# Products of zeros on TensorE in front of the scores of the first two batches

**Profile.** How to read it: one execution, slowest core, us unless ns; L and a number is a source line. 1 busy time by engine, 2 the same in 40 slices (tenths; PEclk the granted TensorE clock), 3 DMA queues, 4 the chain that set the end, 5 groups by cost and what they waited for, 6 DMA issues and landing times.

```text
span 482.0 us, 13833 instructions
## 1 busy us (share of the span) xinstructions
PE 420.1 (87%) x4848; PEld 293.9 (61%) x4848; DVE 341.1 (71%) x1179; ACT 287.3 (60%) x712; POOL 215.3 (45%) x275
## 2 busy tenths in 40 slices
PE   0467789999999999999999999888776899999991
PEld 0244457767677676676767767555555566767660
DVE  3834555988888888888888888776878666665750
ACT  0336457677785786866867768576433464645540
POOL 3024324433344232442334324322814778787864
PEclk9969799999999999999999999999988999999996
DMA  5345072572643525426245184666612799984323
GB/s 176 117 144 168 15 218 91 185 215 89 199 124 102 184 93 169 147 76 213 79 154 171 58 271 131 197 197 210 206 42 78 250 334 239 283 176 116 38 29 38
DMA packets 76790, 72.58 MB, mean 151 GB/s; under 512 B 6872, under 2 KB 68296, under 8 KB 76744
## 3 DMA queue, kind: packets, MB, share of 16 engines
q1 hardware_dynamic: 70600, 64.25, 42.5%
q0 software_dynamic: 6144, 7.73, 8.8%
HBM read 47.29 MB, written 26.38 MB: 153 GB/s over the span
## 4 chain that ended last, share of the span: by engine, by line
PE 74%; DVE 11%; issue 4%; DMA 3%; POOL 2%; ACT 2%; SPq 1%; POOLq 1%; DVEq 0%; ACTq 0%
PE bank L529 8%; PE bank L531 7%; PE bank L530 7%; PE bank L561 6%; PE bank L648 6%; PE bank L574 6%; PE bank L800 5%; PE bank L586 4%; PE bank L831 3%; PE bank L832 3%; PE bank L817 3%; PE bank L546 3%; PE bank L665 3%; PE bank L565 2%; PE bank L547 2%
## 5 line engine op out<-in xcount | busy, mean ns | idle before, releaser
L1057 POOL TENSOR_SCALAR_AFFINE_SELECT a_sq<-a_sq 128x512 f32<-128x512 f32 x128 | 81.2, 645 | 180.4 <-ACT a_sq L863 179.6
L863 ACT ACTIVATE a_sq<-bank 128x384 f32<-128x384 f32 x256 | 107.3, 511 | 16.4 <-PE bank L547 15.9
L529 PE MATMUL bank<-x_hi,w_hi 128*128 128x256 f16 x128 | 37.6, 294 | 6.3 <-DVE x_lo L1186 2.8
L561 PE MATMUL bank<-a_sq,v_w 128*32 128x256 f32 x512 | 40.9, 391 | 0.8 <-POOL a_sq L1057 0.7
L530 PE MATMUL bank<-x_hi,w_lo 128*128 128x256 f16 x128 | 37.5, 293 | 0.0
L531 PE MATMUL bank<-x_lo,w_hi 128*128 128x256 f16 x128 | 37.4, 292 | 0.0
L546 PE MATMUL bank<-q_st,k_st 64*128 64x128 f16 x256 | 26.0, 223 | 7.9 <-issue 3.1
L648 PE MATMUL bank<-wo_s,o_nt 128*128 128x256 f32 x128 | 31.9, 392 | 0.0
L547 PE MATMUL bank<-q_st,k_st 64*128 64x256 f16 x256 | 29.2, 274 | 0.0
L648 PEld LDWEIGHTS bank<-wo_s,o_nt 128*128 128x128 f32 x128 | 23.0, 189 | 8.5 <-issue 6.0
L1065 POOL TENSOR_TENSOR rs<-ve,mhalf 128x2 f32<-128x2 f32 x16 | 11.1, 695 | 38.0 <-DVE ve L1174 38.0
(11 more groups left out here) (296 smaller groups left out, 1364.1 us busy)
## 6 DMA issues: line engine op xcount, KB each, us to landing
k_stack_d<-k_hl SPq DMA_DIRECT2D x32, 256.0 KB, 2.5
q_st<-q_stack_d SPq DMA_DIRECT2D x32, 256.0 KB, 3.3
k_st<-k_stack_d SPq DMA_DIRECT2D x16, 512.0 KB, 4.7
w_gu<-in_wgu SPq DMA_DIRECT2D x16, 384.0 KB, 5.1
rows_d<-row SPq DMA_DIRECT2D x16, 320.0 KB, 2.9
x_all<-in_wgu SPq DMA_DIRECT2D x12, 384.0 KB, 5.1
x_all<-in_x SPq DMA_DIRECT2D x16, 256.0 KB, 4.6
q_stack_d<-q_hl SPq DMA_DIRECT2D x16, 256.0 KB, 2.1
```

The lines of the kernel that those rows point to most:

```text
L529: pe.matmul(o, w[0], xx[0], start=first, stop=False)
L561: pe.matmul(O_BANK[32 * j:32 * j + 32, c:c + 256], v_w[p][:, 0, h, :], a_sq[:, h % 8, 128:384], start=True, stop=False, tile_position=(0, ...
L863: sq = act.activation(a_sq[:, h % 8, :], S_BANK[h % 4][:, 0:384], ACT.Square)
L1057: m = pool.affine_select(out=a, in_=a, pattern=[[0, 2], [0, 2], [1, P]], compare_op=ALU.is_ge, fill=0.0, base=0, channel_multiplier=-1)
```

**Timings so far.**

| | before |
|---|---|
| median of 3 runs | 483.57 us (483.4 to 485.0) |
| profiled execution, its own time | 483.73 us |
| its span, first to last instruction | 482.0 us |
| mean granted TensorE clock | 0.968 |
| TensorE matmul (PE) busy | 420.1 us, 87% of the span |
| VectorE / ScalarE / GpSimd busy | 341.1 / 287.3 / 215.3 us |
| share of PE in the chain that ended last | 74% |

**Task.**

```python
x = x + attention(layernorm(x))          # x: (16, 256, 256)
x = x + moe(layernorm(x))
# attention, 16 heads of 16 features, causal:
q, k = feature_map(xn @ Wq.T), feature_map(xn @ Wk.T)     # layer norm per head
attn = where(tril, einsum("bqhd,bkhd->bhqk", q * D**-0.5, k) ** 2, 0)
o = einsum("bhqk,bkhd->bqhd", attn, v) / (sum(attn, -1) + eps)
out = o @ Wo.T
# moe: softmax gate, the 6 best of 64 experts per token, plus a shared expert
```

**Modification.** In the steps of batches 0 and 1 the transposes of the next batch are taken out of the ordered list and run first, as before, and then TensorE multiplies a 128x128 tile of zeros with 128x512 zeros, in float16, eleven times in step 0 and eight times in step 1. The result goes to the first of the four score banks. In front of the eleven TensorE waits until the zeros are written, in front of the eight until the last two heads of batch 0 that use this bank are squared. The rest of each step follows in the order of before.

```diff
+            zeros = zero[:].bitcast(F16)
+
+            def idle_products(n):
+
+                for _ in range(n):
+                    pe.matmul(S_BANK[0][:, 0:512], zeros[:, 0:128], zeros[:, 128:640], start=True, stop=True)
...
             run(Step(-1, 1), (1, project_v))
-            body(Step(0, 0))
+            run(Step(0, 0), (1, x_transposes))
+            pe.wait_ge(sem("zeroed"), 1)
+            idle_products(11)
+            run(Step(0, 0), *[entry for entry in ORDER if entry[1] is not x_transposes])
             pe.wait_ge(sem("s_in"), 16 * 5)
-            body(Step(1, 1))
+            run(Step(1, 1), (1, x_transposes))
+            pe.wait_ge(sem("square6"), 1)
+            idle_products(8)
+            run(Step(1, 1), *[entry for entry in ORDER if entry[1] is not x_transposes])
             pe.wait_ge(sem("s_ready"), 1)
```

**Outcome.** Run time went down by 0.53%.

| | before | changed |
|---|---|---|
| median of 20 runs each | 483.82 us | 481.8 us |
| ratio to before | | 0.9947 (0.9926 to 0.9968) |
| a second set, changed kernel 12 runs, before 35 | 484.75 us | 480.88 us, ratio 0.9926 (0.9894 to 0.9959) |
| span of the profiled execution | 482.0 us | 477.1 us |
| its mean granted TensorE clock | 0.968 | 0.980 |

The change is faster by half a per cent, 2.6 us by the first ratio (0.0053 x 483.8), 3.6 us by the second.

The account below looks back on a forecast made before the run. TensorE's work was taken to lie on the chain that sets the end, partly at half clock. Projections 2.1 us twice plus transposes 0.4 us made 4.6 us; a little was taken off, giving 479.3 us, range 477.6 to 482.6.

Parts of the forecast that it names:

- The zeros cost nothing: Steps 0 and 1: eleven products (2.4 us) and eight (1.8 us) fit in gaps before the scores, adding no time.
- The rival: Steps 0 and 1: clock stays half, eleven take 4.7 us, delay scores 1.8 us, eight do nothing; 485.4 us; slower given 0.06.
- Both projections at full clock: Steps 0 and 1: some 21 of 24 projection products per step go from half to full clock, 2.1 us, twice.
- four transposes: Four transposes that took 1.06 us would take about 0.6 at full clock, another 0.4 us.
- Where the clock might still fall: Behind the first scores TensorE waits on ScalarE's squares; clock may fall for some projections; a little taken off the gain.
- an earlier start reaches the end whole: Loop behind the first steps has hardly any idle TensorE time, so the 4.6 us earlier start should reach the end.

**Why the prediction was right in its direction and too large in its size.**

The main cause of the measured outcome is TensorE's granted clock. Before, TensorE arrived at the projections of the first two steps after waiting, at 1.2 GHz, and a product of 256 columns took 0.21 us; with the zeros in the wait it stays at 2.4 GHz and a product takes 0.11 us. The run that shows it is the one with the same instructions, waits and order and 16 columns instead of 512: half clock again from 33.5 to 36.5 and from 51 to 56 us, and a time of 1.0016 of before (0.9986 to 1.0045), where the full products gave 0.9947 (0.9926 to 0.9968) and, in a second set of runs, 0.9926 (0.9894 to 0.9959).

- **The zeros cost nothing.** Predicted were 2.4 and 1.8 us in stretches in which TensorE waits anyway. They took 2.69 and 1.89 us in the profiled execution, and its path to the end does not go through them. The margin was thinner than the prediction had it. In three executions of the changed kernel the eleven began between 27.5 and 29.0 us, and TensorE still waited 1.01, 0.27 and 0.47 us for the keys behind them; with the eleven alone they ended some 0.6 us too late for the scores. In one of the three the eight ended at 48.2 us, and the keys of batch 1 had landed at 47.4; TensorE then stood another 0.65 us waiting for VectorE, so nothing was lost. The rival, eleven products at half clock that hold the scores up (485.4 us), did not come: the clock was full from 28.0 to 30.5 us.
- **Both projections at full clock.** Predicted were 2.1 us for each step and 0.4 us for four transposes. Step 0 gave 1.95 us in the trace, and the transposes went from 1.06 to 0.60 us. With the eleven alone step 0 ran at full clock and step 1 at half; with the eight alone it was the other way round. ScalarE's first copy of the output bank in step 2, at 81.63 us on the mean of three executions of the kernel before, came 2.4 us earlier with the eleven alone, 2.9 us with the eight alone (one execution each) and 4.1 us with both (the mean of three). The forecast of the lead, 4.6 us, was 0.5 too high against that mean. That the first trace has just 4.56 us is luck: 3.66 of them were there at 70 us, and 0.9 come from a wait of 0.86 us in front of the scores of batch 2 that the first trace of the kernel before had and another execution of that kernel had not.
- **Where the clock might still fall.** The prediction set something aside for a fall behind the first scores, within the projections. They stayed at full clock in all three executions. In one of them it fell a little later, from 41.5 to 44.5 us, after TensorE had been busy 1.22 us of the 3.0 from 38 to 41; the twelve products of v then took 0.21 us each, and the lead went from 1.95 to 1.24 us. The Trainium skill, TensorE: Matmul & The Clock Gate, section What's actually happening, says that the same kernel shows a different number of slow products from run to run. The traces agree: of three executions of the unchanged kernel two ran the v products of batch 0 at half clock (0.50 from 25.5 to 27.0 us) and one at full (1.00).
- **The step that failed: that an earlier start reaches the end whole.** The sum took 4.6 us from one trace, allowed 0.3 us off, and forecast 479.3 us, a gain of 4.3. Its reason was that TensorE has hardly any idle time behind the first steps. That holds up to 300 us: TensorE was busy 214.2 of the 216 us from 84 us on, and at 347 us 4.4 us of the first trace's 4.56 were left. It does not hold behind: before, TensorE was busy 34.5 of the 40 us from 300 to 340 and 22.5 of the 32 from 340 to 372, and the slices of the profile have it at 6 to 8 tenths from 301 to 386. There executions of one kernel drift apart. From 300 to 390 us, measured against the first trace of the kernel before, the three changed executions moved by -1.0, +4.8 and -0.3 us, and two more of the unchanged kernel by +1.7 and +1.9. The clock falls there, in other places in each execution, and gathers land late: in one execution of the changed kernel a gather took 6.93 us, TensorE stood 3.38 us, the clock was half from 374 to 384.5, and a lead of 4.2 us had become a lag of 0.8. So the medians gained 2.6 us (1.5 to 3.6) and 3.6 us (2.0 to 5.1) by the two ratios; the first interval lies below the 4.3 that was forecast, the second includes it. The term that was mis-sized is the gain: it was one execution's lead, written down as the gain of the median.
- **What stays open.** With the 16-column products, too, TensorE met a fall of the clock behind late gathered rows, at 378 us, and two unchanged executions ran from 300 to 340 us at a mean clock of 0.96 where another had 1.00, so the full products are not needed for such losses. Nothing shows that the change makes them more frequent: from 300 to 390 us the drift is 1.2 us on the mean of three executions of either kernel (the first trace of before counted as 0), and behind the instruction of step 2 they take 401.2 us before and 401.7 after. The spans of these executions differ by 3.6 us on the mean, as much as the second set of runs gained. The 1.5 us by which the first set falls short of the traced lead of 4.1, with an interval of 0.5 to 2.6 from the timing alone, are not explained by these traces; for the second set it is 0.5 us, with an interval that includes zero. Three executions each, with a spread of up to 5 us and from more than one chip, can't decide more.

The mean granted clock over the timed runs tells the same story from the other side: 0.970 in 34 runs of the kernel before and 0.978 in 31 of the changed one. Of 482 us that is, as an estimate, 3.9 us of full clock (0.008 x 482) which the change gave back, part of it on the path. Within the 31 runs of the changed kernel the time also goes with the clock: those with 0.984 or more took 479.4 to 480.6 us, those with 0.974 or less 482.7 to 485.6.

**What to carry to other kernels.**

Where TensorE waits for a transfer and then has a dense stretch on the critical path, look at the granted clock of that stretch first: if it is half, harmless products inside the wait can buy the difference, as long as they end before the transfer lands. Look at more than one trace for that too: here the same eleven products left 1.01 us to spare in one execution, 0.27 in another, and with the eleven alone they ended too late by some 0.6 us. Prove the cause with a control that keeps the instructions and takes away only the columns. And where the profile shows the clock falling at changing places, take a lead from several traces, and expect the median to keep less of it than the best one shows.

**What the runs showed of the hardware that was not expected.**

Products of zeros, whose result nobody reads, kept the clock full: with eight of them in front of the scores of batch 1 (1.89 us), and none in step 0, the granted clock from 51 to 56 us was 1.00; with 16 columns instead of 512 it was 0.50. A fall can come behind short waits: in the stretch with 1.22 us of work in 3.0 us, ahead of the fall at 41.5 us, the single waits were 0.8 and 1.0 us long:

```profile
PE bank L603 <- ACT var_t L911: 1.0, 1, 1.0
PE bank L639 <- DVE k_hl L1204: 0.8, 1, 0.8
```

These are TensorE's waits from 38 to 46 us in the profiled execution of the changed kernel (us in total, times, longest). They do not bring a fall each time: with the eleven alone TensorE was busy the same 1.22 us from 38 to 41, in another execution of the changed kernel 1.46 us, and in both the clock was 1.00 from 41.5 to 44.5.
